# Attention on one core: the products with the values in two rounds of six blocks a head instead of three of four, from a ring of eight places, with the denominators directly ahead of the first round

## The diff under test

A head's 12 products with the values are made in two rounds of six blocks: the first at the place where the first round of four stood, the second behind the scores ahead of the head after next and ahead of the first score blocks of the next head. The middle round, which stood between the scores for the maxima (number 11) and score blocks 9 to 11, is gone from there. The transpose of the maxima now stands behind score blocks 9 to 11, and the fourth score ahead directly behind the third. The denominators of the head before move from behind maximum 7 to directly ahead of the first round; VectorE's inversion moves accordingly, behind maximum 8. The probabilities lie in a ring of eight places of 512 columns instead of areas for rounds, and each exponential waits for the round that frees its place. To make room for the ring, a buffer that is used once at the start shares its memory with later ones (left out below).

```diff
@@ -228,13 +228,19 @@
 
         BLOCKS = [(c, j) for c in range(NC2) for j in range(4 * (c + 1))]
         CHUNKS = [(t, c) for t in range(QT) for c in range(t // 4 + 1)]
-        ROUND = 4
-        ROUNDS = len(BLOCKS) // ROUND
+        ROUND = 6
         WIDTH = [512 - max(0, j * P - c * 512) for c, j in BLOCKS]
-        R_SIZE = [sum(WIDTH[r * ROUND:(r + 1) * ROUND]) for r in range(ROUNDS)]
-        P_SIZE = R_SIZE[0] + R_SIZE[1]
-        R_AT = ((0, R_SIZE[0], 0), (R_SIZE[1], 0, R_SIZE[1]))
-        P_AT = [[R_AT[h][m // ROUND] + sum(WIDTH[m // ROUND * ROUND:m]) for m in range(len(BLOCKS))] for h in range(2)]
+        SLOTS = ((0,), (1, 3), (2,), (4,), (5,), (6,), (7,), (8,), (9, 11), (10,))
+        RING = 8
+        P_SIZE = RING * 512
+        P_TURNS = 4
+        P_AT = [{m: (v * len(SLOTS) + n) % RING * 512 + a * 384 for n, ms in enumerate(SLOTS) for a, m in enumerate(ms)}
+                for v in range(P_TURNS)]
+
+        def p_free(H, m):
+
+            return H * len(BLOCKS) + (ROUND if m < 4 else 2 * ROUND if m < 9 else 3 * ROUND)
+
         ST_BANK = (4, 5, 1)
         STB = len(ST_BANK)
         ST_BANK = (4, 5, 1)
...
@@ -929,7 +935,7 @@
                 for m, (c, j) in enumerate(BLOCKS):
                     off = max(0, j * P - c * 512)
                     den = c_den[c][h]
-                    done, p = H * len(BLOCKS) + (m + 2 * ROUND), c_p[:, P_AT[h][m]:P_AT[h][m] + WIDTH[m]]
+                    done, p = H * len(BLOCKS) + (m + 2 * ROUND), c_p[:, P_AT[H % P_TURNS][m]:P_AT[H % P_TURNS][m] + WIDTH[m]]
                     if c > 0 and j == 0:
                         if nxt or hd + 1 < NH:
                             copy_k(H + 1, 1 - h)
...
@@ -944,7 +950,7 @@
 
                         pool.wait_ge(s_cD, H + 2)
                         pool.sem_inc(s_pass, 1)
-                        pool.tensor_tensor(den[:, :], c_p[:, P_AT[h][m - 1]:P_AT[h][m - 1] + WIDTH[m - 1]], p, ALU.add).then_inc(s_cPa, 2)
+                        pool.tensor_tensor(den[:, :], c_p[:, P_AT[H % P_TURNS][m - 1]:P_AT[H % P_TURNS][m - 1] + WIDTH[m - 1]], p, ALU.add).then_inc(s_cPa, 2)
                     else:
 
                         pool.wait_ge(s_cPa, done)
...
@@ -1262,9 +1268,9 @@
                 skip = P if WIDTH[m] == P else 0
                 act.wait_ge(s_cT, H * len(BLOCKS) + (m + 1))
 
-                act.wait_ge(s_cPu, H * len(BLOCKS) + (m // ROUND * ROUND + ROUND))
-                act.wait_ge(s_cPa, H * len(BLOCKS) + (m // ROUND * ROUND + ROUND))
-                act.activation(c_p[:, P_AT[h][m]:P_AT[h][m] + WIDTH[m]], PS[:, ST_BANK[m % STB], skip:skip + WIDTH[m]], ACT.Exp,
+                act.wait_ge(s_cPu, p_free(H, m))
+                act.wait_ge(s_cPa, p_free(H, m))
+                act.activation(c_p[:, P_AT[H % P_TURNS][m]:P_AT[H % P_TURNS][m] + WIDTH[m]], PS[:, ST_BANK[m % STB], skip:skip + WIDTH[m]], ACT.Exp,
                                scale=ATT_SCALE).then_inc(s_cP, 1)
 
             def take_rows_xT(g, table):
...
@@ -2000,12 +2006,14 @@
                 maxima(4, 5, 6)
                 if fetch:
                     low_xT(b + 1, 0, table)
+                if fetch:
+                    invert(H - 1, 1 - h)
                 maxima(7)
-                if hd:
-                    invert(H - 1, 1 - h)
                 if h == 1 and zs:
                     add_z(b, pair - 1, (2, 3), table)
                 maxima(8)
+                if hd and not fetch:
+                    invert(H - 1, 1 - h)
                 routing(1)
                 if splits(b) and 5 <= hd + 3 < NG:
                     load_moments(hd + 3)
...
@@ -2489,7 +2497,7 @@
                 if m == 0:
                     pe.wait_ge(s_cvh[h], nth * 16 + 16)
                 pe.wait_ge(s_cP, H * len(BLOCKS) + (m + 1 + STB))
-                columns = c_p[:, P_AT[h][m]:P_AT[h][m] + WIDTH[m]].rearrange("p (t a q) -> p t a q", a=2, q=DQ)
+                columns = c_p[:, P_AT[H % P_TURNS][m]:P_AT[H % P_TURNS][m] + WIDTH[m]].rearrange("p (t a q) -> p t a q", a=2, q=DQ)
                 for a in range(2):
                     dst = PS[a * DQ:(a + 1) * DQ, 6 + c, t0 * DQ:4 * DQ].rearrange("p (t q) -> p t q", q=DQ)
                     ins = pe.matmul(dst, c_vh[h][:, j, :], columns[:, :, a, :], start=(j == 0), stop=(t0 == 3))
...
@@ -2594,20 +2602,19 @@
                 maxima(6)
                 if fetch:
                     transpose_x(b + 1, 0, table)
+                    denominators(H - 1, 1 - h)
                     outputs_of(0)
-                    maxima(7)
-                    denominators(H - 1, 1 - h)
-                    maxima(8)
+                    maxima(7, 8)
                 else:
                     projections(0)
                     maxima(7)
-                    if hd:
-                        denominators(H - 1, 1 - h)
                     projections(1)
                     if h == 1:
                         z_units(2, 3)
                     projections(2)
                     maxima(8)
+                    if hd:
+                        denominators(H - 1, 1 - h)
                     outputs_of(0)
 
                 scores_t(H, h, 6)
...
@@ -2620,12 +2627,11 @@
                 if fetch:
                     transpose_x(b + 1, 1, table)
                     projections(0, 1, 2)
-                outputs_of(1)
-                if follows:
-                    transpose_max(H + 1, table)
                 for m in (9, 10, 11):
                     scores_t(H, h, m)
                 mask_t(9, 10, 11)
+                if follows:
+                    transpose_max(H + 1, table)
                 if fetch:
 
                     for k in range(KD):
...
@@ -2635,15 +2641,12 @@
                 maxima_ahead(0)
                 projections(5)
                 maxima_ahead(1)
-                maxima_ahead(2)
+                maxima_ahead(2, 3)
+                outputs_of(1)
                 if follows:
-                    scores_t(H + 1, 1 - h, 0)
-                maxima_ahead(3)
-                if follows:
-                    for m in (1, 2):
+                    for m in (0, 1, 2):
                         scores_t(H + 1, 1 - h, m)
                     mask_t(0, 1, 2)
-                outputs_of(2)
                 if h == 0 and zs:
 
                     pe.wait_ge(s_cym, pair)
```

More of the change, by code:

```diff
@@ L265, in network @@
         after_heads = at[0]
-        R_BYTES = 27200
+        R_BYTES = 24576
         at[0] = top_at = (arena_end - 4 * 2 * KD * NH * DQ) // 32 * 32
@@ L273, in network @@
         assert after_heads <= r_at
-        r_swb = place("r_swb", [P, KD * E1 + KD * 2 * I1 + D], BF16)
         r_gwT = place("r_gwT", [P, KD, E1])
@@ L287, in network @@
         r_idx = place("r_idx", [P, G * K1, 1])
+        r_swb = nc.alloc_sbuf_tensor_at("r_swb", [P, KD * E1 + KD * 2 * I1 + D], BF16, offset=at[0])
         r_oh = place("r_oh", [P, G, K1, E1])
```

## What the kernel has to compute

```python
q = jnp.einsum('qdh,bcd->bhcq', Q, x) * sq
k = jnp.einsum('qdh,bcd->bhcq', K, x) * sq
v = jnp.einsum('vdh,bcd->bhcv', V, x) * sv
att = jnp.einsum('bhcq,bhCq->bhcC', q, k) / d_query
causal = jnp.arange(T)[:, None] >= jnp.arange(T)[None, :]
att = jnp.where(causal, att, -jnp.inf)
p = jax.nn.softmax(att, axis=-1)
y = jnp.einsum('bhcC,bhCv->bhcv', p, v)
z = jnp.einsum('dvh,bhcv->bcd', W, y) * (math.sqrt(d_embed / d_value) / num_heads)
```

## The kernel as it stood

| what | value |
|---|---|
| median of 3 runs | 2140.64 us (2138.80 to 2143.95) |
| profiled execution, its own time | 2142.65 us |
| its span in the profile | 2140.9 us |
| granted TensorE clock, mean | 0.941 of full speed |
| TensorE (PE) busy | 1889.4 us, 88% of the span |
| VectorE (DVE) busy | 1361.5 us, 64% |
| GpSimd (POOL) busy | 1177.9 us, 55% |
| ScalarE (ACT) busy | 1079.1 us, 50% |

### Its profile

How to read it: one execution, slowest core, us unless ns; L and a number is a source line. 1 busy time by engine, 2 the same in 40 slices (tenths; PEclk the granted TensorE clock), 3 DMA queues, 4 the chain that set the end, 5 groups by cost and what they waited for, 6 DMA issues and landing times. The chain is left out here.

```text
span 2140.9 us, 39708 instructions
## 1 busy us (share of the span) xinstructions
PE 1889.4 (88%) x12071; PEld 1430.0 (67%) x12072; DVE 1361.5 (64%) x3652; ACT 1079.1 (50%) x2250; POOL 1177.9 (55%) x1159
## 2 busy tenths in 40 slices
PE   5864999999589999999999999999999999973870
PEld 3553888888466677777777677777777777753750
DVE  7884334434467777657777656777656777653763
ACT  5331333333455556646655646655646655522760
POOL 4364223223216666636687836687836687835782
PEclk9856999999899999999999999999999999977995
DMA  9853433333332111111221111121112111122979
GB/s 335 268 188 119 89 52 49 52 52 49 77 92 56 53 55 49 54 32 53 54 77 41 48 33 53 51 53 47 48 27 59 48 52 51 39 94 70 205 129 257
DMA packets 215682, 177.33 MB, mean 83 GB/s; under 512 B 85442, under 2 KB 200727, under 8 KB 214880
## 3 DMA queue, kind: packets, MB, share of 16 engines
q1 hardware_dynamic: 177904, 138.78, 22.1%
q0 software_dynamic: 28656, 27.61, 8.4%
q10 hardware_dynamic: 8960, 8.92, 1.2%
HBM read 95.05 MB, written 80.72 MB: 82 GB/s over the span
## 5 line engine op out<-in xcount | busy, mean ns | idle before, releaser
L952 POOL TENSOR_TENSOR c_den_late<-c_den_late,c_p 128x512 f32<-128x512 f32 (+3 forms) x384 | 409.9, 1068 | 227.6 <-ACT c_p L1267 183.5
L1267 ACT ACTIVATE c_p<-PS 128x512 f32<-128x512 f32 (+3 forms) x768 | 343.6, 491 | 196.1 <-PE PS L2483 119.0
L2452 PE MATMUL PS<-c_k,c_q 128*128 128x512 f32 (+2 forms) x768 | 289.3, 377 | 18.1 <-DVE c_max L1838 6.7
L2495 PE MATMUL PS<-c_p,c_vh 128*64 128x256 f32 (+3 forms) x3072 | 292.5, 333 | 0.0
L2475 PE MATMUL PS<-c_q,c_k 128*128 128x512 f32 (+2 forms) x768 | 283.7, 373 | 1.8 <-DMA c_q<-c_mr 1.2
L888 POOL DMA_INDIRECT acc<-b_y,b_tok x71 | 110.5, 1557 | 272.8 <-ACT b_y L1137 241.7
L2495 PEld LDWEIGHTS PS<-c_p,c_vh 128*64 128x64 f32 x3072 | 194.6, 137 | 96.0 <-issue 38.1
L2476 PE MATMUL PS<-c_q,c_k 128*128 128x512 f32 (+2 forms) x768 | 258.4, 348 | 0.0
L1258 ACT ACTIVATE c_q<-PS 64x512 fp32r<-64x512 f32 x256 | 151.0, 590 | 208.6 <-PE PS L2439 205.4
L1845 DVE CUSTOM_DVE_ANT_0 PS<-PS,c_maskq,c_max 128x128 f32<-128x128 f32 (+3 forms) x256 | 143.1, 559 | 105.5 <-PE PS L2452 71.5
L1838 DVE TENSOR_REDUCE c_max<-PS 128x1 f32<-128x512 f32 x256 | 175.5, 685 | 54.2 <-PE PS L2452 53.6
(11 more groups left out here) (304 smaller groups left out, 4009.7 us busy)
## 6 DMA issues: line engine op xcount, KB each, us to landing
c_vh<-c_v SPq DMA_DIRECT2D x64, 256.0 KB, 3.2
c_rrow<-rden SPq DMA_DIRECT2D x63, 256.0 KB, 3.6
routed<-b_empty SPq DMA_DIRECT2D x32, 289.0 KB, 10.2
d_xe<-routed SPq DMA_DIRECT2D x32, 289.0 KB, 4.0
b_xt<-routed SPq DMA_DIRECT2D x71, 130.0 KB, 2.1
b_w12T<-in_w12T_dram SPq DMA_DIRECT2D x16, 512.0 KB, 13.9
d_acc<-acc SPq DMA_DIRECT2D x16, 512.0 KB, 9.0
c_st_hi<-wqk_split SPq DMA_DIRECT2D x48, 128.0 KB
```

Of the source, the lines that this page charges most:

```text
L952: pool.tensor_tensor(den[:, off:], den[:, off:], p, ALU.add).then_inc(s_cPa, 1)
L1267: act.activation(c_p[:, P_AT[h][m]:P_AT[h][m] + WIDTH[m]], PS[:, ST_BANK[m % STB], skip:skip + WIDTH[m]], ACT.Exp, scale=ATT_SCALE).then_i ...
L2452: pe.matmul(PS[:, 2 + use[0], 0:max(w, 256)], c_q1[h][:, t * P:(t + 1) * P], c_k1[h][:, c * 512:c * 512 + max(w, 256)], start=True, stop=T ...
L2495: ins = pe.matmul(dst, c_vh[h][:, j, :], columns[:, :, a, :], start=(j == 0), stop=(t0 == 3))
```

## Timing with the edit

New time over old: 1.0614, so slower.

| | before | changed |
|---|---|---|
| median | 2139.78 us (2138.80 to 2143.95) | 2273.75 us (2268.97 to 2274.38) |
| profiled execution: its own time, span | 2142.65, 2140.9 us | 2268.97, 2267.2 us |

The changed kernel takes 1.0614 times as long (95% interval 1.0599 to 1.0628): 134 us more. The page after shows the same instructions (39708), and every engine's busy time within 3% of before. TensorE's grew by 36 us; the other 90 of the 126 us that the span grew are time in which it stands idle.

A forecast was written before the change was run, and what follows sets the result against it. TensorE, without slack in the attention stage, was taken as the bound. Waits of some 1.8 us a head, 105 us in 60 heads, less 35 won, made 70 us more: 2206 us predicted, range 2170 to 2235, chance of slower 0.82.

The forecast's parts named there:

- The projections wait for VectorE, 1.1 us a head: Behind score block 6: without the middle round TensorE arrives after 3.6 us, the bank frees after 4.7; 1.1 us a head lost.
- The fourth maximum ahead waits, 0.4 us a head: Maxima ahead: the fourth, directly behind the third, waits for VectorE's reading of the second, about 0.4 us.
- Block 3 waits for the first exponential in half of the heads, 0.6 us: Head's turn: in half of the heads block 3, directly behind blocks 0 to 2, waits 0.6 us for their first exponential.
- Won, 35 us: Rounds on TensorE: one fewer saves about 0.35 us a head, denominators beside a round perhaps 0.2; together some 35 us.
- blocks 0 to 3 hide block 4's wait for VectorE's inversion of the denominators: First round: block 4's wait for the inversion hides behind blocks 0 to 3, so no loss was put down.
- The ring does not bind: Ring of eight places for the probabilities: it should not bind; no loss was put down.
- The strongest way to the other side, VectorE running ahead during the longer first round: First round: VectorE runs ahead, waits shrink to 0.3 us a head, time about 2125 us; chance of faster 0.11.
- The forecast's own 70 us more: Whole kernel: 105 us of waits in 60 heads, less the 35 won, gives 70 us more.

## Afterwards

### Why the prediction had the direction and half of the size

The main cause of the 134 us is the order on TensorE, not the ring. The products with the values had been the work under which VectorE and ScalarE emptied the PSUM banks that TensorE needs next. The change moved the middle round (1.88 us from its start to the next instruction) away from behind maximum 11, and put the last one ahead of the next head's first score blocks instead of behind them. TensorE, which had no idle time, then waits for banks in every head. With the products of blocks 6 to 8 alone put back in the middle the kernel took 2207.3 us instead of 2273.75; with the late order alone put back it took 2205.8. With the ring and the denominators' new place, but the old rounds and order, it took 2137.9 us against 2141.2 before.

The table adds up, over 63 heads, the distances from one matmul's start to the next one's, grouped by place, in us against the kernel before. The columns are the changed kernel, the same with blocks 6 to 8 back in the middle, with the late order back, with both, and with both and the maxima's transpose back ahead of score block 9.

| place on TensorE | changed | middle | late | both | and transpose |
|---|---|---|---|---|---|
| score block 10 to the projections | +90.9 | +2.4 | +93.6 | +4.4 | +1.2 |
| second to fourth maximum ahead | +39.2 | +34.5 | +7.1 | +13.0 | +5.1 |
| block 0; masks of blocks 0 to 2 | +15.4 | +15.1 | +0.9 | +6.3 | -0.1 |
| start of a head, blocks 3 and 4, maxima 4 and 5 | 0.0 | +2.5 | -2.5 | +16.2 | +15.0 |
| products with the values | +3.2 | +17.9 | -2.8 | +15.3 | +27.4 |
| steps into and out of the middle round | -11.4 | +1.0 | -11.4 | +0.9 | -0.5 |
| denominators and their steps | -9.6 | -9.2 | -10.5 | -10.2 | -10.7 |
| all else | +3.2 | +2.4 | -8.7 | +0.6 | +0.1 |
| sum | +130.8 | +66.5 | +65.7 | +46.6 | +37.5 |

Point by point:

- **The projections wait for VectorE, 1.1 us a head: the mechanism was right, the size too small.** The projections were forecast to start when their bank comes free, 4.7 us after score block 6, and start after 4.71. The step that failed is when TensorE would be there: 3.6 us had been reckoned, but in the traces the work without waits is 2.26 us to the end of maximum 11 and 1.0 for score blocks 9 to 11, their masks and the transpose, 3.3 in all. The reckoning had a slip (its terms 2.3, 1.1 and 0.1 make 3.5), and it took the first two from the kernel before, where they hold 0.18 us of steps into and out of the middle round, which went with it. So the wait is 1.44 us a head, 91 us and not 66. It shows as three stops (block 11 for the exponential of block 8, the transpose for maximum 11, the projections for the low part) that are one wait: when the exponential of block 8 was put first on ScalarE, the first stop went, the second grew by as much, and the time was 2270 instead of 2274.
- **The fourth maximum ahead waits, 0.4 us a head: right, but its neighbours were left out.** The distance from the third to the fourth grows by 0.39 us. Behind the fourth 0.17 more are lost, 0.09 of which is the step into the round that now follows it. In six heads in which VectorE has routing work to do, the third waits 1.05 us too. In all 39 us where 24 had been put down.
- **Block 3 waits for the first exponential in half of the heads, 0.6 us: right in kind, near in sum by luck.** It waits 0.74 us, but at 20 of the 63 turns between heads, so 15 us where 18 had been put down. The table's 15 us are made up otherwise: 9 at the masks, which are followed by this wait and no longer by the step into a round, and 7 at block 0, which now starts behind a round.
- **Won, 35 us: about 30 came, and a wait that had been put at nothing took 12 back.** A round costs about 0.34 us beyond its blocks in the traces (0.05 at its first matmul, 0.10 behind its last, about 0.1 each on the matmul ahead and the first behind), as forecast, and the denominators' new place returns 0.09 us at maximum 7 and 0.10 at the projection behind. The step that failed is the forecast that blocks 0 to 3 hide block 4's wait for VectorE's inversion of the denominators. They do not quite: in 56 of the 64 heads block 4 starts 0.10 us after the inversion ends and the six blocks take 2.21 us, where they take 2.11 in the first head of each batch, in which block 4 has nothing to wait for. In the three heads that also transpose the next batch the inversion comes late and the round takes 4.18 us. That makes 12 us in the trace; no run took this wait away alone. The rows of products, steps and denominators sum to -17.8 us with it.
- **The ring does not bind: right.** Not one exponential of the changed kernel is seen waiting for GpSimd or for a round. With the ring alone beside the denominators' place most heads took 0.2 us less than before; three heads at a lower granted clock took 2.7 us more, and two others up to 0.64.
- **The strongest way to the other side, VectorE running ahead during the longer first round, could not happen.** VectorE's chain begins with maximum 9, which TensorE makes behind that round. In the changed kernel VectorE stood idle for 1.25 us ahead of maximum 9, where it had 0.97 before.

So these waits come to 145 us (91, 39 and 15), where the forecast's terms make 108 (66, 24 and 18; it wrote 105), the inversion's to 12 instead of none, and the gain to 30 instead of 35; with 3 us of all else that is the 131 us of the trace. The forecast's own 70 us more would have been 2210 us, not 2206, a slip that changes nothing.

The Trainium skill, page TensorEngine Tiling (Array Packing), section Key Properties, says: "Mode switching requires drain". This trace agrees: the matmul ahead of a round of 64-column products is followed 0.32 us after its start instead of 0.24, and the first one behind takes 0.34 instead of 0.24. The Trainium skill, page Perfetto Trace Analysis, section Per-instruction lifecycle, says that a matmul's end in a profile is estimated from its size. This trace agrees: the idle time shown ahead of the projections is 0.36 us where they start 0.63 us after the transpose instead of 0.03.

**Covers are not additive.** The two partial returns gave 66 and 68 us, but together 82. The same twelve blocks have to cover three places: behind maximum 11, behind the third maximum ahead, and the turn of the heads. With only three blocks (0.81 us) at the turn, the first maxima of the next head wait for VectorE (+16 us) and block 0 for the maxima's DMA; putting the transpose back returned 13 us. The 38 us that stayed with both and the transpose back are mainly the head's start (+15), the maxima ahead (+5) and products in rounds of six, three and three (+27), less the denominators' gain (11). The 27 us are three waits: block 4's for the inversion (11), the transpose's for maximum 11 (11), and within the middle round block 8's for its own exponential (5), 0.05 us after the end of which it starts in 59 of the 64 heads. These shares were read from the distances; no run took one of them away by itself.

### What to carry to other kernels

When the bounding engine has no idle time, a block of its work may be what hides the others' latency: before moving one, measure the chain on the other engines from the instruction ahead of it to the one behind, and take the work that stays in between from start-to-start distances, not from a sum of old gaps. Several stops in a row on one queue are one wait if one chain ends last; removing the first only moves it, so test by removing one. Merging rounds saves a small fixed price per round (0.34 us here) and is worth it only if what is left still covers every bank that has to come free (1.44 us here). It also moves the waits inside the round to an earlier time: here one of them took back 12 of the 30 us won.

### What was not expected of the hardware

- The waits of the changed kernel did not lower TensorE's clock: the granted clock is 1.00, full speed, over the attention (627 to 2010 us), with TensorE busy for 92% of it (1271.5 of 1382.6 us). In the run with the ring and the old rounds it was 0.91 for 55 us, with TensorE busy for 89%.
- Within a round of products, going on to the other PSUM bank costs nothing that shows. The six blocks change banks at block 4. In the first heads of the four batches, where block 4 waits for nothing, it starts 0.05 us after the last matmul of block 3 starts, the same distance as between the two halves of block 3.
